# A decoder layer on one core: the values of a head pair moved from the even step to the odd step before it

**Profile.** How to read it: one execution, slowest core, us unless ns; L and a number is a source line. 1 busy time by engine, 2 the same in 40 slices (tenths; PEclk the granted TensorE clock), 3 DMA queues, 4 the chain that set the end, 5 groups by cost and what they waited for, 6 DMA issues and landing times.

```text
span 2468.9 us, 36955 instructions
## 1 busy us (share of the span) xinstructions
PE 2407.5 (98%) x13080; PEld 2065.3 (84%) x13080; DVE 1733.1 (70%) x3603; ACT 1496.0 (61%) x3213; POOL 569.5 (23%) x476
## 2 busy tenths in 40 slices
PE   8999999999999999999999999999999999979998
PEld 6888888888888888888888888888888888868886
DVE  4566666756787776666777766666777777778786
ACT  5655556665666665655665565655665666646764
POOL 2211101220121222221121131311212111265452
PEclk9999999999999999999999999999999999999999
DMA  8344454444333245434323345236222333432233
GB/s 309 121 165 150 145 165 155 146 144 147 118 103 107 84 136 185 141 101 138 107 84 107 107 158 187 101 116 193 89 98 87 124 124 116 152 118 86 86 112 111
DMA packets 168981, 322.36 MB, mean 131 GB/s; under 512 B 20320, under 2 KB 78432, under 8 KB 166240
## 3 DMA queue, kind: packets, MB, share of 16 engines
q1 hardware_dynamic: 168800, 320.00, 38.6%
HBM read 250.74 MB, written 69.21 MB: 130 GB/s over the span
## 4 chain that ended last, share of the span: by engine, by line
PE 86%; DVE 6%; ACT 4%; issue 1%; DMA 1%; POOL 0%; SPq 0%; DVEq 0%; POOLq 0%
PE ps L739 27%; PE ps L605 10%; PE ps L759 8%; PE ps L622 5%; PE ps L825 5%; PE ps L589 5%; PE ps L713 3%; PE ps L673 3%; PE ps L676 3%; PE ps L675 3%; PE ps L674 3%; PE ps L677 2%; PE ps L799 2%; PE ps L703 2%; PE ps L779 2%
## 5 line engine op out<-in xcount | busy, mean ns | idle before, releaser
L739 PE MATMUL ps<-wvo,outT 128*128 128x512 f32 x3072 | 743.1, 396 | 11.0 <-DVE outT L1234 4.8
L739 PEld LDWEIGHTS ps<-wvo,outT 128*128 128x128 f32 x3072 | 570.0, 189 | 137.3 <-issue 16.9
L1356 DVE TENSOR_TENSOR y<-ps,y 128x512 f32<-128x512 f32 x512 | 334.4, 682 | 110.2 <-PE ps L739 105.6
L960 ACT ACTIVATE prob<-ps,nmax 128x512 f32<-128x512 f32 (+3 forms) x512 | 266.9, 525 | 175.2 <-DVE nmax L1281 166.7
L605 PE MATMUL ps<-cq,wabs 128*128 128x512 f32 x1152 | 292.0, 398 | 2.9 <-DVE outT L1234 1.9
L967 ACT ACTIVATE prob<-prob,rinv 128x512 f32<-128x512 f32 (+3 forms) x512 | 246.1, 552 | 57.4 <-DVE rinv L1533 57.4
L1649 POOL TENSOR_TENSOR r_turn<-r_turn,sin 128x512 f32<-128x512 f32 x64 | 82.3, 1286 | 850.7 <-ACT r_turn L939 850.7
L1281 DVE TENSOR_REDUCE nmax<-ps 128x1 f32<-128x512 f32 (+3 forms) x512 | 251.5, 491 | 17.5
L605 PEld LDWEIGHTS ps<-cq,wabs 128*128 128x128 f32 x1152 | 210.0, 188 | 45.5 <-issue 3.6
L759 PE MATMUL ps<-pT,kv 128*128 128x512 f32 (+1 forms) x1152 | 233.9, 356 | 4.6 <-DVE y L1356 4.6
L759 PEld LDWEIGHTS ps<-pT,kv 128*128 128x128 f32 x1152 | 196.5, 188 | 40.9 <-DVE y L1356 5.3
(11 more groups left out here) (174 smaller groups left out, 4546.6 us busy)
## 6 DMA issues: line engine op xcount, KB each, us to landing
wvo<-keep_o SPq DMA_DIRECT2D x192, 512.0 KB, 5.3
wabs<-keep_q SPq DMA_DIRECT2D x288, 192.0 KB, 2.5
keep_o<-wvo SPq DMA_DIRECT2D x64, 512.0 KB, 5.2
wv_raw<-wvp SPq DMA_DIRECT2D x16, 1152.0 KB, 6.8
keep_q<-wabs SPq DMA_DIRECT2D x96, 192.0 KB, 2.8
pw_raw<-wdm SPq DMA_DIRECT2D x30, 512.0 KB, 3.6
wq_raw<-wqp SPq DMA_DIRECT2D x32, 256.0 KB, 2.6
y<-x SPq DMA_DIRECT2D x4, 2048.0 KB, 11.3
```

The costliest lines, as they stand in the source:

```text
L739: last = nc.tensor.matmul(dst, outT[oi][:, p % 2, hh, P * i:P * i + P], wvo[wi][:, hh, SEQ * g:SEQ * g + SEQ], start=(hh == 0 and c == 0), ...
L960: nc.scalar.activation(prob[:, PCOL[i]:PCOL[i] + P * (i + 1)], ps[:, bk, c0:c0 + P * (i + 1)], ACT.Exp, bias=nmax[:, i:i + 1], accum_out=r ...
L1356: nc.vector.tensor_tensor(dst, full(name), dst, ALU.add).then_inc(drained[bank_of(name)], 1)
```

**Old kernel.**

| what | value |
|---|---|
| time, median of 3 runs | 2468.5 us |
| time of the profiled execution | 2470.88 us |
| its span | 2468.9 us |
| granted TensorE clock, mean | 0.996 |
| TensorE (PE) busy | 2407.5 us, 98% |
| weight loads (PEld) busy | 2065.3 us, 84% |
| VectorE (DVE) busy | 1733.1 us, 70% |
| ScalarE (ACT) busy | 1496.0 us, 61% |
| GpSimd (POOL) busy | 569.5 us, 23% |
| share of the chain that ended last | PE 86%, DVE 6%, ACT 4%, issue 1%, DMA 1% |

**Computes.**

```python
c_q    = x @ w_q_down                     # 512 x 384
c_kv   = x @ w_kv_down                    # 512 x 128
q_lat  = einsum('bhsd,hdr->bhsr', c_q @ w_q_up_nope, w_uk)
scores = (q_lat . c_kv + rope(c_q @ w_q_up_rope) . rope(x @ w_k_rope)) / sqrt(192)
probs  = softmax(causal(scores))
out_lat = einsum('bhst,btr->bhsr', probs, c_kv)     # "values" in the kernel
out     = (out_lat @ w_uv^T) @ w_out                # "outputs", w_uv and w_out multiplied ahead
x = layernorm(x + out)
x = layernorm(x + cross_attention(x, ctx)); x = layernorm(x + ffn_int8(x))
```

**Patch.** The two banks of a pair's values are claimed, computed and drained in the odd step (the step of the pair's second head), after the scores and ahead of the outputs, on all three engines. Before, they stood at the beginning of the even step behind it. On ScalarE the copies then stand near the end of the odd step, behind the softmax of the next head (in the last step, which has no scores behind it, right after the turned probabilities); on VectorE they stand ahead of the four additions of the outputs. The order of the ring follows.

```diff
@@ ring_uses(n)
-    if n % 2 == 0 and 2 <= n <= N:
-        out += [("av", n // 2 - 1, k) for k in range(2)]
     turns = [(t[0], n) for t in TPARTS if 0 <= n < N]
...
     out += [("pk",) + key for key in turns_in(n)]
+    if n % 2 and 0 < n < N:
+        out += [("av", n // 2, k) for k in range(2)]
@@ TensorE, step(n)
-                    if n % 2 == 0 and 2 <= n <= N:
-                        values(n // 2 - 1)
...
+                    if n % 2 and 0 < n < N:
+                        values(n // 2)
                     cross("xv", cross_values)
                     if out:
                         outputs(n - 2, (0, 1))
@@ ScalarE, step(n)
-                    if n % 2 == 0 and 2 <= n <= N:
-                        values_high(n // 2 - 1)
...
+                    if n == N - 1:
+                        values_high(n // 2)
                     turned_rows(n)
...
+                    if n % 2 and 0 < n < N - 1:
+                        values_high(n // 2)
                     next_batch(n)
@@ VectorE, step(n)
-                    if n % 2 == 0 and 2 <= n <= N:
-                        values_low(n // 2 - 1)
...
+                    if n % 2 and 0 < n < N:
+                        values_low(n // 2)
                     for i in range(SB):
```

**Outcome.** Slower: a run takes 2.6% more time than it did.

The changed kernel takes 2531.14 us (median of 4 runs, 2528.69 to 2534.57) against 2468.31 us for the kernel before (4 runs): 1.0255 times as long, 95% interval 1.0241 to 1.027. The forecast was 2465.5 us, with a range up to 2475.

A forecast was written before the change was run, and what follows sets the result against it. The prediction took TensorE to bound the attention steps. Its terms, -4.6 - 1.9 - 2.4 + 1 + 5 = -2.9 us, gave about 2465.5 us, with a range of 2457 to 2475 us.

The forecast's parts named there:

- What bounds the kernel: Attention steps: TensorE bounds them, its matmuls following one another almost without a gap, with small waits.
- The end of the normalisation, taken as fixed: ScalarE, odd step: softmax time unchanged, normalisation ends at 1305.43, and the copies of the values come behind it.
- The wait for the first values bank: Plain odd step: fourth output block retakes the bank at 1308.6, copies and subtractions end near 1307.4, so no wait.
- the added waits: Even steps: queries wait for the third output block's bank behind late additions, 0.1 us in each of 64 pairs, 5 us.
- The waits taken away: TensorE: values' waits for banks freed by output additions, 4.6 us, and queries' waits for the values' drain, 1.9 us, go.
- The last pair: Step 128: half of the 4.76 us output wait removed, 2.4 us; last odd step: values wait for probabilities' split, 1 us lost.
- The other side: Odd steps: late values drain and additions hold up TensorE 0.3 us in each of 64, 2478 us; slower by over 0.2%: 0.21.

**Why the prediction was wrong.**

**The main cause.** Most of the slowdown, 2468.3 to 2531.1 us, comes from 12 of the 128 steps and the step behind each: 52.8 of the 59.1 us between the spans of the two traces. They are the odd steps in which the cross attention of the sequence before multiplies its own values on TensorE. There the change put the pair's values ahead of that product. With the two exchanged, and the ring's order with them, the kernel took 2478.9 us. The three stretches that hold these steps (steps 5 to 16 of sequences 2, 3 and 4) took 579.0 us in all, against 579.2 us before the change and 632.0 us in the changed kernel. Two things meet in these steps:

- VectorE waits for the cross attention's product ahead of the reciprocal of the softmax sums. The product now comes 3.6 us later, the wait grew to between 2.3 and 3.3 us in such a step, and behind it reciprocal, normalisation, the copies of the pair's values and the subtraction that frees their bank are all late. With the reciprocal put ahead of that wait, alone, the kernel took 2488.2 us, and 41.4 of the 52.8 us were gone. The Trainium skill, in "PSUM — Partial Sum Buffer", section "Engine vs sequencer instructions", says that the queues of ScalarE and VectorE are strictly first in, first out. The trace agrees: ScalarE had finished the last of the softmax sums at 735.70 us, and the reciprocal began at 737.97, behind the cross attention's sums.
- The cross attention's product takes two places of the ring of five banks. So the second output block, not the fourth, takes the first values bank again, and waits 3.0 us for it. With the copies alone moved ahead of the normalisation, so that the bank is free as soon as the reciprocal is done, this wait fell to 0.4 us though the softmax stayed late, and 44.7 of the 52.8 us were gone.

The two shares overlap, since either repair takes most of the wait away. The ring's order alone, with VectorE as late as in the changed kernel, was not tried.

**What bounds the kernel: right.** I said that TensorE bounds these steps, with hardly a gap. It did, and so every wait put into its order went into the time.

**The end of the normalisation, taken as fixed: the step that failed, and the larger part.** The forecast said that the work between a head's scores and the turning of its probabilities stays the same, so the softmax has the same time, and it set the copies of the values behind a normalisation that ends when it did before. The turning of the probabilities indeed hardly waited (2.2 us in all, 1.0 us before). But the forecast counted only TensorE's work. In these steps the reciprocal, and the normalisation with it, came 2.2 to 3.2 us later, because a product that VectorE waits for had moved; without that wait ahead of the reciprocal 41.4 of the 52.8 us were gone.

**The wait for the first values bank: failed with it.** The forecast said that the fourth output block takes this bank again, 4.1 us after the outputs begin, when the subtractions are done, and "that wait is not met in a plain step". In plain steps that held: over the first 25 steps the two kernels keep together within 0.3 us. The forecast did not count the ring for the steps with the cross attention's product, though it stands between values and outputs in the changed order. And the rows from which it timed the plain step were not of a plain step. The outputs that begin at 1300.79 us in the kernel before belong to step 9 of sequence 3, and right ahead of them stands the cross attention's product; in the changed kernel the second output block of that very step waits 2.97 us:

```profile
1299.09 1.90 PE L799 MATMUL ps<-vb,xpT 128*128 128x66 f32 x16
```

```profile
1325.12 1.64 PE L739 MATMUL ps<-wvo,outT 128*128 128x512 f32 x6
...
1329.73 5.71 PE L739 MATMUL ps<-wvo,outT 128*128 128x512 f32 x18 [2.97 <-DVE outT L1236]
```

By the forecast's own times the second block would begin at 1304.5 + 1.4 = 1305.9 us, and the bank would be free some 1.2 us behind the end of the normalisation, at 1306.6: an estimate of 0.7 us of wait, the 1.4 us taken from the pace of the blocks (5.73 us for four) and the 1.2 us from the kernel with the reciprocal put ahead. In that kernel the wait measured 0.73 us in step 7 of sequence 2; with the normalisation late as well it was 3 us. For the added waits the forecast gave 5 us, for queries behind late additions, and no such row stands in the trace; the measured loss in those 12 steps is 52.8 us.

**The waits taken away: given back.** I counted 4.6 us of values waiting for banks and 1.9 us of queries waiting for the values' drain. Both rows are gone from the trace. But the values now wait 4.7 us for the low parts of the turned probabilities (and 1.3 us more in the last pair), and the queries 2.3 us for a key copy.

**The last pair: wrong sign.** I counted half of the 4.8 us wait in step 128 as won, less 1 us lost for values right behind the probabilities. That 1 us measured 1.3 us. But the wait itself was no fault of the values' place: VectorE was busy with the feed-forward's weights, 4.6 us of them right ahead of the subtraction. In the changed kernel TensorE meets such weights at a later output block and waits 5.5 us. The other wait of 2.3 us, which I set beside it, stands 19 us later, and the changed kernel has it too. With the last pair put back, beside the exchange above, the kernel took 2472.5 instead of 2478.9 us: the place costs 6.5 us.

**The other side, as I put it.** A late drain of the values was named, as 0.3 us in each of the 64 odd steps, 2478 us. The late drain was right, but it came from VectorE's wait and the ring, not from the copies' place on ScalarE alone; it was 4.4 us in each of 12 steps and nearly nothing in the rest.

**What to carry to other kernels.**

When work moves in a ring of buffers, count the ring again for every kind of step, above all for those in which optional work stands between the two: the distance of a buffer's next use is set there. Rows that stand for a plain step have to come from one. And look at what comes later because of the move: an engine that runs in order may wait for it ahead of something urgent, here a reciprocal of 0.18 us that held up ScalarE, the drain and TensorE. A wait for an engine that is late with other work is not won by moving what it happened to be seen at.

**What the runs showed of the hardware.**

Part of the loss is TensorE's clock. In 8 of the 12 steps TensorE ran at the lower of its clock's two levels, 1.2 and 2.4 GHz, for a while behind the 3 us wait: the granted clock of the next 4.4 us was 0.50 to 0.68. In 4 it stayed at 1.00, after waits of the same length (2.97 to 3.15 us in all 12). The changed kernel in stretches of TensorE: right behind the wait of step 7 of sequence 2, the stretch after that, and right behind the wait of step 9 (columns: stretch, its length, PE busy with the number of matmuls, granted clock, DMA share, GB/s).

```profile
741.40:745.80 4.40, 4.40 (x18) 0.61 0.00 0
745.80:750.00 4.20, 4.20 (x28) 1.00 0.00 0
...
780.90:785.10 4.20, 4.18 (x18) 1.00 0.00 0
```

With the clock at 1.00 such a step and the one behind it lost 3.3 to 3.5 us, with the fall 4.6 to 5.9 us. So the falls make up some 12 us of the 52.8, 8 times the difference of the means (an estimate). The Trainium skill, in "TensorE: Matmul & The Clock Gate", Part 1, says that the clock is throttled by default and that activity releases the throttle. The trace agrees in that the clock is back at 1.00 in the 4.2 us of busy matmuls that follow in the rows above. The 0.61 is a mean over a stretch with both levels. With the reciprocal put ahead of VectorE's wait, the second block waits 0.73 us, and the stretch behind it shows 1.00, as do the three stretches of cross attention as wholes:

```profile
738.90:743.50 4.60, 4.59 (x26) 1.00 0.00 0
```

So a 3 us wait of the busiest engine cost 1.3 to 1.6 us more where the clock fell, and once 2.6 us; with the shorter wait that part was gone as well.
